# Product-key retrieval: logits split by a side's peak on VectorE from the copied scores, and the place comparison laid out the other way round

**Profiler page.** How to read it: one execution, slowest core, us unless ns; L and a number is a source line. 1 busy time by engine, 2 the same in 40 slices (tenths; PEclk the granted TensorE clock), 3 DMA queues, 4 the chain that set the end, 5 groups by cost and what they waited for, 6 DMA issues and landing times. The chain is left out here.

```text
span 3935.1 us, 51423 instructions
## 1 busy us (share of the span) xinstructions
PE 3134.7 (80%) x15227; PEld 1918.1 (49%) x15392; DVE 2513.3 (64%) x7263; ACT 1367.3 (35%) x3003; POOL 1208.1 (31%) x1222
## 2 busy tenths in 40 slices
PE   5447769997998998998999788678794734999787
PEld 4335654554554554544555454445573532444363
DVE  3588859987996996454656511355544457999812
ACT  2224445554554554542222300142333333000033
POOL 1077764663663665101000012140000001554400
PEclk8668979999999999999999878878896667999879
DMA  0123334434444443430000200000000004000000
GB/s 8 60 56 92 117 97 115 121 94 119 116 117 95 116 115 111 107 67 30 24 23 25 84 0 0 19 1 15 4 0 2 0 4 107 0 0 0 1 7 6
DMA packets 132981, 204.20 MB, mean 52 GB/s; under 512 B 41614, under 2 KB 101719, under 8 KB 129307
## 3 DMA queue, kind: packets, MB, share of 16 engines
q1 hardware_dynamic: 105115, 144.92, 14.6%
q0 software_dynamic: 27648, 56.68, 5.3%
HBM read 140.86 MB, written 10.03 MB: 38 GB/s over the span
## 5 line engine op out<-in xcount | busy, mean ns | idle before, releaser
L981 POOL DMA_INDIRECT pk_drawn<-in_rows,pk_row_of x864 | 866.1, 1002 | 576.1 <-issue 270.8
L1062 PE MATMUL psum<-pk_W,pk_kv 128*128 128x512 f32 (+1 forms) x1600 | 761.0, 558 | 2.8 <-issue 2.7
L1392 DVE SCALAR_TENSOR_TENSOR pk_W<-psum,pk_E 128x512 f32<-128x512 f32 (+1 forms) x800 | 506.6, 634 | 326.0 <-ACT pk_E L1218 301.8
L1218 ACT ACTIVATE pk_E<-psum 128x512 f32<-128x512 f32 (+1 forms) x800 | 441.7, 553 | 694.0 <-PE psum L1052 673.4
L3003 PE MATMUL psum<-tree_w,tree_x 128*128 128x512 bf16 x1692 | 382.2, 381 | 113.3 <-PEq L120 91.1
L1051 PE MATMUL psum<-pk_stack,pk_spread 128*128 128x512 bf16 (+1 forms) x711 | 258.4, 363 | 153.5 <-DVE pk_W L1392 97.1
L1062 PEld LDWEIGHTS psum<-pk_W,pk_kv 128*128 128x128 f32 x1600 | 296.7, 194 | 102.9 <-issue 9.0
L3003 PEld LDWEIGHTS psum<-tree_w,tree_x 128*128 (+1 forms) x1728 | 168.5, 99 | 313.4 <-issue 123.4
L1052 PE MATMUL psum<-pk_stack,pk_spread 128*128 128x512 bf16 (+1 forms) x800 | 290.5, 363 | 33.6 <-DMA pk_stack<-pk_marks 19.8
L3074 DVE COPY_PREDICATED leaf_acc<-leaf_path,psum 128x512 f32<-128x512 uint32 x468 | 310.4, 729 | 5.6 <-PE psum L3003 3.3
L1152 ACT ACTIVATE pk_drawn<-pk_drawn,pk_weight 128x128 f32<-128x128 f32 x864 | 273.2, 392 | 31.1 <-DMA pk_drawn<-in_rows,pk_row_of 31.1
(11 more groups left out here) (577 smaller groups left out, 5313.5 us busy)
## 6 DMA issues: line engine op xcount, KB each, us to landing
pk_kv<-in_kv SPq DMA_DIRECT2D x25, 2048.0 KB
pk_stack<-pk_parts SPq DMA_DIRECT2D x480, 64.0 KB
pk_drawn<-in_rows,pk_row_of POOLq DMA_INDIRECT x864
pk_stack<-pk_marks SPq DMA_DIRECT2D x160, 64.0 KB
peer_soft_kv<-peer_kept SPq DMA_DIRECT2D x32, 288.0 KB, 2.8
tree_weights_x<-in_tree_w SPq DMA_DIRECT2D x32, 256.0 KB, 4.6
peer_kept<-pk_made SPq DMA_DIRECT2D x20, 256.0 KB, 2.2
pk_stack<-pk_parts SPq DMA_DIRECT2D x120, 32.0 KB
```

Of the source, the lines that this page charges most:

```text
L981: nc.gpsimd.indirect_dma_start(drawn[:, m % 2, r, :], None, I["rows"][:, :], bass.IndirectOffsetOnAxis(ap=row_of[:, t % 2, j, r:r + 1], ax ...
L1062: nc.tensor.matmul(ps[:, 4, 0:N], kv[:, k % 2, c, :], W[:, n % 3, 0:N], start=(c == 0), stop=(c == CHUNKS - 1)).then_inc(acc_done, 1)
L1218: nc.scalar.activation(E[:, n % 2, 0:width(k)], ps[:, 2 + n % 2, 0:width(k)], ACT.Exp).then_inc(e_made, 1)
L1392: nc.vector.scalar_tensor_tensor(W[:, n % 3, 0:width(k)], ps[:, n % 2, 0:width(k)], TOP + 0.5, E[:, n % 2, 0:width(k)], ALU.is_gt, ALU.mul ...
```

**Starting point.**

- median of 3 runs: 3940.12 us (3936.88 to 3949.41)
- profiled execution: 3936.88 us, span 3935.1 us
- mean granted TensorE clock: 0.884
- TensorE matmuls busy: 3134.7 us (80%)
- VectorE busy: 2513.3 us (64%)
- ScalarE busy: 1367.3 us (35%)
- GpSimd busy: 1208.1 us (31%)

**Reference program.**

```python
def _pk(x, Wq_pk, pk_keys):
    q = (x @ Wq_pk).reshape(b, n, 2, 8, 32).transpose(2, 0, 1, 3, 4)
    sim = jnp.einsum('pbnhd,pkhd->pbnhk', q, pk_keys)          # 64 scores a side
    scores, idx = jax.lax.top_k(sim, 16)
    index = (idx[0][..., :, None] + 64 * idx[1][..., None, :]).reshape(b, n, 8, 256)
    score = (scores[0][..., :, None] + scores[1][..., None, :]).reshape(b, n, 8, 256)
    final_scores, pk_idx = jax.lax.top_k(score, 16)
    return jax.nn.softmax(final_scores, axis=-1), jnp.take_along_axis(index, pk_idx, axis=-1)

k = jnp.einsum('bnhk,bnhkd->bnhd', kv_scores, keys_table[ind])    # and v from values_table
```

**Patch.** ScalarE no longer copies the scores into `logits`; VectorE makes both sides of `logits` from `sim` at the end of a tile's choosing, and subtracts that side's own peak, the largest score, from each side, so the peak of the pair is no longer added to `logs`. With this PSUM bank 5 is free after the copy into `sim`, `sim` is released at the end of the tile (`split`) instead of after the side lists, and `peaks` is kept for one tile alone. The comparison that turns a place among 50 into a one-hot is laid out [50, 16] instead of [16, 50]: it reads `place16` and `count64` with 16 adjacent elements inside and drops the table `count50`, and the product that follows reads its result across the rows. There are two more pieces, and pieces are dealt 15 to 11 turns instead of 4 to 3, in the same 36-turn slots.

```diff
@@ -821,7 +821,7 @@
         cand = at.sb("cand", [P, HEADS + DRAWN_HEADS, PAIRED])
         fvals = at.sb("fvals", [P, HEADS, TOP])
         depth = at.sb("depth", [P, DENSE_HEADS, TOP])
-        peaks = at.sb("peaks", [P, 4, HEADS])
+        peaks = at.sb("peaks", [P, HEADS])
         sums = at.sb("sums", [P, 4, HEADS])
         logs = at.sb("logs", [P, 4, DENSE_HEADS])
         count64 = at.sb("count64", [P, KEYS, TOP], BF16)
@@ -839,8 +839,7 @@
         first_row = at.sb("first_row", [P, DRAWN_HEADS, TOP])
         place = at.sb("place", [P, DRAWN_HEADS, TOP], U32)
         place16 = at.sb("place16", [P, DRAWN_HEADS, TOP], BF16)
-        at_place = at.sb("at_place", [P, TOP, PAIRED], BF16)
-        count50 = at.sb("count50", [P, PAIRED], BF16)
+        at_place = at.sb("at_place", [P, PAIRED, TOP], BF16)
         found = at.sb("found", [P, TOP])
         row_of = at.sb("row_of", [P, 2, DRAWN_HEADS, TOP], U32)
         inv_sums = at.sb("inv_sums", [P, DRAWN_HEADS])
@@ -848,10 +847,10 @@
         drawn = at.sb("drawn", [P, 2, TOP, P])
         drawn_out = at.sb("drawn_out", [P, 2, P])
         (consts, spread_made, ranked_made, pk_made, pk_copied, sims_made, sims_copied, shifted, exped, summed, logged,
-         onehots, marks_made, marks_copied, listed, logits_copied, normal, turned, hi_made, left_made, mid_made, lo_made, x_made, e_made,
+         onehots, marks_made, marks_copied, split, normal, turned, hi_made, left_made, mid_made, lo_made, x_made, e_made,
          w_made, acc_done, acc_copied, vec, rows_found, weights_made, scaled, drawn_made, drawn_copied) = (at.sem(n) for n in (
             "consts", "spread_made", "ranked_made", "pk_made", "pk_copied", "sims_made", "sims_copied", "shifted", "exped",
-            "summed", "logged", "onehots_made", "marks_made", "marks_copied", "tops_listed", "logits_copied", "logits_normal", "logits_turned", "hi_made",
+            "summed", "logged", "onehots_made", "marks_made", "marks_copied", "logits_made", "logits_normal", "logits_turned", "hi_made",
             "left_made", "mid_made", "lo_made", "x_made", "e_made", "w_made", "acc_done", "acc_copied", "vector_steps",
             "rows_found", "weights_made", "rows_scaled", "drawn_made", "drawn_copied"))
         kv_landed = [at.sem(f"kv_landed{s}") for s in range(2)]
@@ -968,8 +967,6 @@
                 for r in range(TOP):
                     last = nc.gpsimd.memset(inverse[:, r:r + 1], 1.0 / (TOP - r))
                 last.then_inc(consts, 1)
-                nc.gpsimd.iota(count50[:, :], [[1, PAIRED]], base=0, channel_multiplier=0,
-                               allow_small_or_imprecise_dtypes=True).then_inc(consts, 1)
                 for j in range(DRAWN_HEADS):
                     last = nc.gpsimd.memset(first_row[:, j, :], float((DENSE_HEADS + j) * KEYS * KEYS))
                 last.then_inc(consts, 1)
@@ -1002,7 +999,7 @@
 
                 def sims(t, side):
                     pe.wait_ge(pk_copied, t + 1)
-                    take_bank(5, logits_copied, 2 * t + side + 1)
+                    take_bank(5, sims_copied, 2 * t + side + 1)
                     for c in range(2):
                         last = nc.tensor.matmul(ps[:, 5, c * 256:(c + 1) * 256], pkT[:, 2 * side + c, :],
                                                 keys[:, 2 * side + c, :], start=True, stop=True)
@@ -1116,15 +1113,9 @@
                 def copy_sims(t, side):
                     act.wait_ge(sims_made, 2 * t + side + 1)
                     if t >= 2 and side == 0:
-                        act.wait_ge(listed, t - 1)
+                        act.wait_ge(split, t - 1)
                     nc.scalar.activation(sim[:, t % 2, side, :, :], ps[:, 5, :].rearrange("p (q n) -> p q n", n=KEYS),
                                          ACT.Copy).then_inc(sims_copied, 1)
-                    g = group_of[t]
-                    if t == first_tile[g] and g >= 2 and side == 0:
-                        act.wait_ge(turned, DENSE_HEADS * (g - 1))
-                    nc.scalar.activation(logits[:, g % 2, t - first_tile[g], :, side, :],
-                                         ps[:, 5, 0:DENSE_HEADS * KEYS].rearrange("p (q n) -> p q n", n=KEYS),
-                                         ACT.Copy).then_inc(logits_copied, 1)
 
                 def exp_top(t):
                     act.wait_ge(shifted, t + 1)
@@ -1252,6 +1243,7 @@
                     X = sim[:, t % 2, :, :, :]
                     dve.wait_ge(sims_copied, 2 * t + 2)
                     if t:
+                        dve.wait_ge(split, t)
                         steps.settle()
                     for lo, of in ((0, X), (8, rest)):
                         for q in range(2 * HEADS):
@@ -1271,7 +1263,7 @@
                                 steps.add(nc.vector.match_replace(rest[:, s, h, :], vals[:, s, h, 0:8], of[:, s, h, :], LOWEST))
                                 if q % 4 == 3:
                                     yield
-                            steps.settle(apart=listed)
+                            steps.settle()
                     steps.settle()
                     steps.do(nc.vector.tensor_copy(idf[:, :, :, :], ids[:, :, :, :]))
                     steps.add(nc.vector.tensor_copy(vals[:, 0, HEADS:, :], idf[:, 0, DENSE_HEADS:, :]))
@@ -1299,8 +1291,8 @@
                         steps.settle()
                     steps.add(nc.vector.tensor_scalar(cand[:, 0:DENSE_HEADS, :], cand[:, 0:DENSE_HEADS, :], LOWEST, None, ALU.is_equal))
                     steps.add(nc.vector.tensor_copy(place16[:, :, :], place[:, :, :]))
-                    steps.do(nc.vector.tensor_tensor(peaks[:, t - first_tile[g], :], vals[:, 0, 0:HEADS, 0], vals[:, 1, 0:HEADS, 0], ALU.add))
-                    nc.vector.tensor_tensor(fvals[:, :, :], fvals[:, :, :], over(peaks[:, t - first_tile[g], :], TOP), ALU.subtract
+                    steps.do(nc.vector.tensor_tensor(peaks[:, :], vals[:, 0, 0:HEADS, 0], vals[:, 1, 0:HEADS, 0], ALU.add))
+                    nc.vector.tensor_tensor(fvals[:, :, :], fvals[:, :, :], over(peaks[:, :], TOP), ALU.subtract
                                             ).then_inc(shifted, 1)
                     yield
                     for (a, n, w), lo in zip(STRIPS, STRIP_AT):
@@ -1327,9 +1319,9 @@
                             j = h
                             product = rest[:, :, :, :].rearrange("p s h n -> p (s h n)")[:, 0:TOP * PAIRED].rearrange(
                                 "p (r n) -> p r n", n=PAIRED)
-                            steps.do(nc.vector.tensor_tensor(at_place[:, :, :], over(place16[:, j, :], PAIRED), rows_of(count50[:, :], TOP),
+                            steps.do(nc.vector.tensor_tensor(at_place[:, :, :], rows_of(place16[:, j, :], PAIRED), count64[:, 0:PAIRED, :],
                                                              ALU.is_equal))
-                            steps.do(nc.vector.tensor_tensor(product, at_place[:, :, :],
+                            steps.do(nc.vector.tensor_tensor(product, at_place[:, :, :].rearrange("p n r -> p r n"),
                                                              rows_of(cand[:, HEADS + j, :], TOP), ALU.mult))
                             yield
                             if t >= 2:
@@ -1351,14 +1343,19 @@
                             nc.vector.tensor_tensor(weight[:, t % 2, :, :], fvals[:, DENSE_HEADS:, :], over(inv_sums[:, :], TOP), ALU.mult
                                                     ).then_inc(weights_made, 1)
                             yield
+                    if t == first_tile[g] and g >= 2:
+                        dve.wait_ge(turned, DENSE_HEADS * (g - 1))
+                    L = logits[:, g % 2, :, :, :, :]
+                    steps.add(nc.vector.tensor_tensor(L[:, i, :, 0, :], X[:, 0, 0:DENSE_HEADS, :], over(vals[:, 0, 0:DENSE_HEADS, 0], KEYS), ALU.subtract))
+                    yield
+                    nc.vector.tensor_tensor(L[:, i, :, 1, :], X[:, 1, 0:DENSE_HEADS, :], over(vals[:, 1, 0:DENSE_HEADS, 0], KEYS), ALU.subtract
+                                            ).then_inc(split, 1)
+                    yield
                     if t + 1 in first_tile:
                         steps.settle()
                         dve.wait_ge(logged, g + 1)
-                        dve.wait_ge(logits_copied, 2 * first_tile[g + 1])
-                        L = logits[:, g % 2, :, :, 0, :]
-                        steps.do(nc.vector.tensor_tensor(logs[:, 0:n, :], logs[:, 0:n, :], peaks[:, 0:n, 0:DENSE_HEADS], ALU.add))
                         for i in range(n):
-                            last = nc.vector.tensor_tensor(L[:, i, :, :], L[:, i, :, :], over(logs[:, i, :], KEYS), ALU.subtract)
+                            last = nc.vector.tensor_tensor(L[:, i, :, 0, :], L[:, i, :, 0, :], over(logs[:, i, :], KEYS), ALU.subtract)
                             yield
                         last.then_inc(normal, 1)
 
@@ -1374,7 +1371,7 @@
```

(6 more changed lines are left out.)

**Outcome.** New time over old: 1.0084, so slower.

The changed kernel took 3976.0 us (median of 5 runs, 3969.04 to 3980.98) against 3940.12 us (median of 5): ratio 1.0084, 95% interval 1.0065 to 1.0103. It is slower by about 33 us. The profiled execution took 3980.28 us, its span is 3978.4 us, the mean granted TensorE clock 0.882.

A forecast was written before the change was run, and what follows sets the result against it. TensorE and VectorE were taken as nearly full where a tile is chosen. Added VectorE work of +1.3 us per tile costs 7 us in six tiles and 5 in twelve, less 2 of ScalarE: +10, 3950 us, 8 in 10 between 3927 and 3968.

The forecast's parts named there:

- Where new pieces fall changes little: In the chunk loop's slots: dealing pieces 15 per 11 turns instead of 4 per 3 changes little; no time given.
- The sum of the rest: Whole kernel: 7 us from six tiles, 5 us from twelve, less 2 us of ScalarE relief, +10 us.
- the sum had 5: Twelve tiles pay a third of +1.3 us each, since the subtractions fall into light turns at a slot's end: 5 us.
- the 7 us that they were given: Six tiles, in the narrow group and ahead of the loop, pay 90% of +1.3 us each: 7 us.
- the comparison of places: VectorE, three times per tile: packed like a bf16 multiplication, it falls from 983 to about 560 ns, -0.42 us each.
- a price from reductions: Product reading across rows: 0.67 ns more per element, from crosswise against straight reductions; +0.53 us for 800 elements, three times.
- The two subtractions at the slot's end: VectorE gains two subtractions like the 486 ns one, +0.97 us per tile, partly hidden in the slot's light last turns.
- the narrow group would pay 90% of its added work: Loop's first group, VectorE 89 of 100 us: with the two tiles ahead, six tiles pay 90%, 7 us.
- The strongest case against the forecast: Crosswise bf16 read free, comparisons save 23 us in crowded turns, subtractions hide: about 3925 us; faster given 0.22.

**Why the prediction was wrong.**

The main cause of the measured outcome, a loss of 33 us, is where two existing pieces of VectorE work fall, not the work that was added: their place is worth 26 us. The change deals VectorE's choosing pieces 15 to 11 turns instead of 4 to 3. (A slot is the 36 turns of the chunk loop in which one tile is chosen; W is the masked weight that VectorE hands to TensorE once a turn.) This puts two pieces, the first top 8 of the pairs and the search and removal behind it, 3.1 us together, between one W and the next at turn 16 of a slot, where TensorE has nothing to do but its chunk. The crowding was undone in the changed kernel by setting the search and removal, and the second top 8 that follows it, one turn later: the ratio to the kernel before fell from 1.0084 to 1.0022 (1.0009 to 1.0035), 3946.5 us instead of 3976.0. With the same two steps set a turn earlier in the kernel before, and nothing else changed, it took 3979.8 us (1.0104). Both directions show it.

- "Where new pieces fall changes little": this is the step that failed. It was put at nothing without a reason; the forecast was made from shares of busy time, and not from what TensorE does in the turn that gets two heavy pieces. The 15 to 11 dealing alone, with no work added, gave a ratio of 1.0096. In the kernel's order TensorE needs a turn's W only two turns later, so a gap between two W costs what is left of it when TensorE has done its queued work. A stretch of 3.74 us between two W is in the kernel before too, at turn 18, but there TensorE works through a projection (1.16 us) and two sets of drawn rows (1.16 and 1.05 us) and stands idle for 0.63 us. At turn 16 the same stretch leaves it idle for 2.11 us.
- The second half of the miss is the clock, which the prediction did not speak of. After that 2.11 us gap TensorE's granted clock fell to 0.55 over the next 7.15 us, the 1.2 GHz level, in which a chunk's product took 1.91 us instead of 1.02. Ten turns with such a fall took 25.09 us and without one 21.85 us, so a fall costs 3.2 us. It came in five of the twelve full-width tiles, though all twelve had the same gap; the fifth was half as long and cost only about 0.2 us. That is about 13 of the 26 us, and the gaps themselves are the other 13. The page "TensorE: Matmul & The Clock Gate" of the Trainium skill says, in its section "What's actually happening", that the throttled level is the default and that activity releases it. The rows agree: the level fell after the gap and rose again once TensorE had been busy without a break. Which tiles fall is not settled by these runs.
- The sum of the rest, +10 us, was near. With the change's dealing undone and all else of it kept, the ratio was 1.0022 (1.0005 to 1.0039), about 9 us. That is in part luck: a tile got 1.73 us of VectorE work more and not 1.3, the twelve full-width tiles paid 7.9 us where the sum had 5, and the other six cannot be shown to have paid the 7 us that they were given.
- Inside it, the comparison of places fell from 983 to 585 ns, forecast 560. The product behind it now reads across the rows of the comparison's result; that read was rightly taken to cost, but by a price from reductions that was too low: the product went from 993 to 1643 ns, +0.65 us where +0.53 was forecast, 0.81 ns an element instead of 0.67. The page "SBUF — State Buffer" of the Trainium skill describes lines of 16 bytes in its section "Door 1: The DMA port swizzle", and a penalty for every access that crosses to a new one; this read steps 32 bytes from element to element, and the rows agree with it in direction. The layout alone gave 1.0016 (1.0000 to 1.0033).
- The two subtractions at the slot's end were said to be partly hidden. They seem to be hidden nearly whole: moving the logits to VectorE alone gave 1.0002 (0.9987 to 1.0017) with 17 us of VectorE work more, and the full-width part of the loop took 1.9 us more for 11.6 us of it. What ScalarE's 16 us less bought cannot be told apart from this.
- That the narrow group would pay 90% of its added work is not borne out. It was read from VectorE's 89 of 100 us. The narrow group took 288.1 us before, 290.2 in the changed kernel with the crowding undone as above, 290.7 with all of its dealing undone and 292.5 in the changed kernel itself, so 2 to 4 us for 4 times 1.73 = 6.9 us of work; but the layout alone, with some 3 us of work, took 292.9 us. These are single profiled executions, and what limits that group stays open: the granted clock was below 1 in it before the change too (0.91 from 400 to 500 us).

The strongest case against the forecast was put on the fast side, with the crosswise read free. It is not free. (The terms of that case give 3940 - 23 - 2 = 3915 us, and not 3925, unless a part of the saving was meant to be lost.) The time lay 8 us above the top of the range, because of the dealing.

**What to carry to other kernels.**

Where background work is cut into pieces and dealt between the steps of a pipeline, judge a new dealing turn by turn: for each turn put the time from one hand-over to the next beside the work that the consumer has queued in the same turn. Here two heavy pieces in one turn left TensorE idle for 0.6 us beside turns in which it was heavy too, and for 2.1 us beside light ones. Look for the longest single wait beside the sum of waits: where the two pieces had been set a turn later, the waits for W in the full-width part summed to 57.5 us against 46.1 before and the kernel lost 0.2%, with no wait above 1.3 us. In the changed kernel the longest went from 1.5 to 2.1 us, and the clock fell behind it.

**What the runs showed of the hardware.**

- An idle gap of 2.11 us in TensorE was followed by a fall to the 1.2 GHz level in 5 of 12 tiles of the changed kernel (and one of 2.10 us in 6 of 12 with the 15 to 11 dealing alone), and one of 2.3 us, with the two steps set a turn earlier in the kernel before, in 5 of 12. In the kernel before, the longest gaps for W, 1.3 to 1.5 us, came in turn 28 of each of the twelve slots, and the clock stayed at 1.00 there. Why a fall follows in some tiles and not in others with the same gap is not shown.
- A VectorE multiplication of 800 elements with one bf16 operand read at a step of 32 bytes took 1643 ns; with the operand read straight 993 ns. So this operand's step cost 0.81 ns an element, in an operation whose other operands are f32.
